# Softmax denominators of a chunked cross-attention: from small matmuls to sums on GpSimd and VectorE, with new orders of work

## The edit

The mask matmuls (`pe_den`) go, and with them two masks of the constants (1,148 of their columns). GpSimd adds the exponentials of a half in three steps, from 64 keys to 8 partial sums, before ScalarE overwrites them with the transposed ones; VectorE sums the 8 and takes reciprocals in query layout; ScalarE repeats each reciprocal 16 times (`rwide`, which uses the memory of `zT`), and four transposes replace the spreading matmuls. The transposes of the halves use other PSUM banks (2, 3 and 0, 1 in place of 1, 2 and 2, 3). The calls in the loops of TensorE, ScalarE, VectorE and GpSimd stand in a new order, and the routing on VectorE is split into `vec_group` and `vec_route`.

```diff
 def pe_av1(e, i):
     e.wait_ge(SEM["a_prT"], i + 1)
+    after(e, SEM["a_pTa"], i - 1)
 def pe_x1T(e, i):
+    e.wait_ge(SEM["a_x1"], i + 1)
+    after(e, SEM["a_pTb"], min(i, nseq))
-def pe_den(e, i):
-    e.wait_ge(SEM["a_pTb"], i + 1)
-    for n in range(NP):
-        for t in range(T):
-            for a in range(2):
-                group = 32 * (2 * t + a)
-                m = e.matmul(bank[3][group:group + 32, 0:CH],
-                             c("denmask")[:, 62 * a + 30 - 2 * n:62 * a + 62 - 2 * n],
-                             own[t][:, n, a * CH:(a + 1) * CH], start=n == 0, stop=n == NP - 1)
-    m.then_inc(SEM["p_den"], 1)
 def pe_spread(e, i):
-    e.wait_ge(SEM["v_rden"], i + 1)
-    for t in range(T):
-        for a in range(2):
-            for g in range(DK):
-                for j in range(4):
-                    m = e.matmul(bank[3][32 * j:32 * j + 32, at], c("spread")[:, dims:dims + 32], rden[:, :], ...)
+    e.wait_ge(SEM["a_rwide"], i + 1)
+    for t in range(T):
+        for hf in range(DK):
+            at = (t * DK + hf) * 8
+            m = transpose(e, bank[3][:, hf * S + t * P:hf * S + (t + 1) * P],
+                          rwide[:, at:at + 8, :].rearrange("p n d -> p (n d)"))
 def act_pTa(e, i):
     e.wait_ge(SEM["p_pTa"], i + 1)
+    e.wait_ge(SEM["g_tree"], TREE * 2 * i + 1)
 def act_pTb(e, i):
     e.wait_ge(SEM["p_pTb"], i + 1)
+    e.wait_ge(SEM["g_tree"], TREE * 2 * i + TREE + 1)
+def act_rwide(e, i):
+    e.wait_ge(SEM["v_rden"], i + 1)
+    e.activation(rwide[:, :, :],
+                 rden[:, :, :].rearrange("p n (s o) -> p (n s) o", o=1).to_broadcast([P, T * DK * 4 * 2, HD]),
+                 ACT.Copy).then_inc(SEM["a_rwide"], 1)
 def vec_rden(e, i, ch):
-    e.wait_ge(SEM["p_den"], i + 1)
-    e.reciprocal(rden[:, :], bank[3][:, 0:CH]).then_inc(SEM["v_rden"], 1)
+    e.wait_ge(SEM["g_den"], 2 * i + 2)
+    for t in range(T):
+        m = e.tensor_reduce(dsum[:, t, :, :, :].rearrange("p h j s -> p j h s"),
+                            dpart[:, t, :, :].rearrange("p (j h s) c -> p j h s c", j=4, h=DK), AX.X, ALU.add)
+    ch(m)
+    total = dsum[:, :, :, :, :].rearrange("p t h j s -> p (t h j) s")
+    e.reciprocal(rden[0:CH, :, :], total[0:CH, :, :])
+    for hh in range(2):
+        m = e.reciprocal(rden[CH:P, :, hh], total[CH:P, :, 1 - hh])
+    m.then_inc(SEM["v_rden"], 1)
+def pool_tree(e, i, half):
+    e.wait_ge(SEM[("a_sha", "a_shb")[half]], i + 1)
+    src = (sha, shb)[half][:, :, :].rearrange("p j (b c) -> p (j b) c", c=CH)
+    done = TREE * (2 * i + half)
+    after(e, SEM["g_den"], 2 * i + half)
+    e.tensor_tensor(tree[:, :, :], src[:, :, 0:32], src[:, :, 32:64], ALU.add).then_inc(SEM["g_tree"], 1)
+    e.wait_ge(SEM["g_tree"], done + 1)
+    e.tensor_tensor(tree[:, :, 0:16], tree[:, :, 0:16], tree[:, :, 16:32], ALU.add).then_inc(SEM["g_tree"], 1)
+    e.wait_ge(SEM["g_tree"], done + 2)
+    e.tensor_tensor(dpart[:, half, :, :], tree[:, :, 0:8], tree[:, :, 8:16], ALU.add)\
+        .then_inc(SEM["g_den"], 1)
```

The orders around it, one step of each loop (`name-2` is the call for sequence `t-2`):

```diff
 # TensorE, from the first transposes on
-pTa-2 gate-4 v x1T-1 pTb-2 k prT den-2 av1 av2-2 spread-2 q-1 rank-4 out2-2
+pTa-2 gate-4 v prT pTb-2 av1 x1T-1 k rank-4 av2-2 spread-2 q-1 out2-2
 # ScalarE, from the tanh of the self-attention on
-tanh pTa-2 shb-2 pr gates-4 pTb-2 x1T-1 prT row-4 num-2 k norm2-3 q-1 v
+tanh shb-2 pTa-2 gates-4 pr prT pTb-2 rwide-2 norm2-3 x1T-1 row-4 num-2 k q-1 v
 # VectorE, from the subtraction of the second half on
-shb-2 th route-4 hs1-4 choice-4 rden-2 x1 o-2 hs2-5 key-4 x2-2
+shb-2 group-4 th hs1-4 rden-2 route-4 choice-4 x1 hs2-5 o-2 key-4 x2-2
 # GpSimd
-scatterb-6 scattera-5 xc xc2-2 rs2-3 rs1
+scatterb-6 rs2-3 tree-2(0) xc tree-2(1) scattera-5 xc2-2 rs1
```

More of the change, by code:

```diff
@@ L34 @@
     "a_gb", "a_hbT", "a_hg", "a_norm", "a_num", "a_pTb", "a_pr", "a_prT", "a_q", "a_row", "a_sc", "a_sha", "a_shb", "a_tanh",
-    "a_v", "a_vo", "a_x1", "a_x1T", "a_x2", "a_x2T", "a_xbT", "a_z", "g_frs", "g_iota", "g_pow1", "g_pow2", "g_rs1",
+    "a_v", "a_vo", "a_rwide", "a_pTa", "g_tree", "g_den", "a_x1", "a_x1T", "a_x2", "a_x2T", "a_xbT", "a_z", "g_frs", "g_iota", "g_pow1", "g_pow2", "g_rs1",
     "g_rs2", "g_add", "g_xc", "g_xc2", "ld_cT", "ld_const", "ld_hs", "ld_qk", "ld_vo", "ld_w", "st_hs0", "st_hs1", "ld_wq", "ld_we", "ld_x", "ld_xT",
-    "p_av1", "p_av2", "p_den", "p_down", "p_gu", "p_hbT", "p_k", "p_out2", "p_pTa", "p_pTb", "p_prT", "p_q", "p_rank",
+    "p_av1", "p_av2", "p_down", "p_gu", "p_hbT", "p_k", "p_out2", "p_pTa", "p_pTb", "p_prT", "p_q", "p_rank",
     "p_router", "p_s1", "p_s2", "p_setup", "p_sg", "p_spread", "p_su", "p_sum", "p_tab", "p_vo", "p_x1T", "p_x2T",
     "p_xbT", "p_z", "st_zrow", "v_adr", "v_fve", "v_h1", "v_hb", "v_hb1", "v_hs", "v_key", "v_msel",
-    "v_mx", "v_mxa", "v_mxb", "v_nblk", "v_nmr", "v_o", "v_onehot", "v_own", "v_place", "v_r", "v_rden", "v_rep", "v_route",
+    "v_mx", "v_mxa", "v_mxb", "v_nblk", "v_nmr", "v_o", "v_onehot", "v_own", "v_place", "v_r", "v_rden", "v_rep", "v_route", "v_gsel",
     "v_setup", "v_sha", "v_shb", "v_sum", "v_tab", "v_ve1", "v_ve2", "v_yb", "v_zrow",
@@ L91, in constants @@
         (p[:, None] // HD % 2 == np.arange(2)[None]),
-        np.concatenate([((np.arange(62)[None] - 30) % 16 // 2 == 0) & (np.arange(62)[None] >= 30) &
-                        (p[:, None] // CH == (a + np.arange(62)[None]) % 2) for a in range(2)], axis=1),
-        np.concatenate([p[:, None] == 32 * q + np.arange(D)[None] // HD for q in range(4)], axis=1),
         np.tile(np.arange(E) * region + P + 1.0, (P, 1)),
@@ L104, in constants @@
     at, out = 0, {}
-    for name, a in zip(("ident", "before", "ones", "headmask", "denmask", "spread", "region", "upto", "number",
+    for name, a in zip(("ident", "before", "ones", "headmask", "region", "upto", "number",
                         "part", "part32", "minus", "round", "nowhere"), parts):
@@ L227, in build @@
         shb = sa("shb", [P, 4, 4 * CH])
-        rden = sa("rden", [P, CH])
+        dpart = sa("dpart", [P, T, 16, CH // 8])
+        dsum = sa("dsum", [P, T, DK, 4, 2])
+        rden = sa("rden", [P, T * DK * 4, 2])
+        rwide = zT[:, :, :].rearrange("p k (n d) -> p (k n) d", d=HD)
         num = sa("num", [P, DK, S])
+        tree = num[:, :, :].rearrange("p k (n c) -> p (k n) c", c=CH // 2)
         xc2 = [sa(f"xc2{u}", [P, T, D]) for u in range(2)]
@@ L345, in build @@
         LAST = nseq - 1
+        TREE = 2
         def live(i):
@@ L479, in pe_pTa @@
                 for j in range(4):
-                    m = transpose(e, bank[(1, 2)[hf]][:, j * P:(j + 1) * P],
+                    m = transpose(e, bank[(2, 3)[hf]][:, j * P:(j + 1) * P],
                                   sha[:, j, hf * P:(hf + 1) * P])
@@ L487, in pe_pTb, with pe_av2 @@
                 for j in range(4):
-                    m = transpose(e, bank[(2, 3)[hf]][:, j * P:(j + 1) * P],
+                    m = transpose(e, bank[(0, 1)[hf]][:, j * P:(j + 1) * P],
                                   shb[:, j, hf * P:(hf + 1) * P])
             m.then_inc(SEM["p_pTb"], 1)
-        def pe_den(e, i):
+        def pe_av2(e, i):
             e.wait_ge(SEM["a_pTb"], i + 1)
-            own = (sha[:, :, :].rearrange("p j x -> p (j x)").rearrange("p (n q) -> p n q", q=P),
-                   shb[:, :, :].rearrange("p j x -> p (j x)").rearrange("p (n q) -> p n q", q=P))
-            for n in range(NP):
-                for t in range(T):
-                    for a in range(2):
-                        group = 32 * (2 * t + a)
-                        m = e.matmul(bank[3][group:group + 32, 0:CH],
-                                     c("denmask")[:, 62 * a + 30 - 2 * n:62 * a + 62 - 2 * n],
-                                     own[t][:, n, a * CH:(a + 1) * CH], start=n == 0, stop=n == NP - 1)
-            m.then_inc(SEM["p_den"], 1)
-        def pe_av2(e, i):
             after(e, SEM["v_h1"], i - 1)
@@ L518, in pe_spread @@
         def pe_spread(e, i):
-            e.wait_ge(SEM["v_rden"], i + 1)
+            e.wait_ge(SEM["a_rwide"], i + 1)
             for t in range(T):
-                for a in range(2):
-                    for g in range(DK):
-                        at = slice(g * S + t * P + a * CH, g * S + t * P + (a + 1) * CH)
-                        for j in range(4):
-                            dims = (2 * t + a) * D + g * P + 32 * j
-                            m = e.matmul(bank[3][32 * j:32 * j + 32, at], c("spread")[:, dims:dims + 32], rden[:, :],
-                                         start=True, stop=True)
+                for hf in range(DK):
+                    at = (t * DK + hf) * 8
+                    m = transpose(e, bank[3][:, hf * S + t * P:hf * S + (t + 1) * P],
+                                  rwide[:, at:at + 8, :].rearrange("p n d -> p (n d)"))
             m.then_inc(SEM["p_spread"], 1)
@@ L783, in _ @@
                     pe_v(e, t)
[L784 to L789, removed]
                 if live(t):
@@ L792, in _ @@
```

(73 more changed lines are left out.)

## What the kernel has to compute

```python
x = layernorm(x + self_attention(x))          # theta = 0.5 + 0.2*sigmoid + 0.15*tanh + 0.1*relu, then softmax
x = layernorm(x + cross_attention(x, ctx))    # 16 heads of 16, chunks of 64 rows
x = layernorm(x + experts(x) + shared(x))     # 4 of 32 experts for each row

# cross_attention, one chunk of 64 queries against the same chunk of 64 keys:
scores = jnp.einsum('bnqhd,bnkhd->bnhqk', qh, kh) / np.sqrt(hd)
attn = jax.nn.softmax(scores, axis=-1)
out = jnp.einsum('bnhqk,bnkhd->bnqhd', attn, vh).reshape(b, seq, e)
return out @ out_proj_w.T + out_proj_b
```

## Baseline

| what | value |
|---|---|
| time, median of 3 runs | 784.87 us (783.56 to 787.07) |
| the profiled execution's own span | 818.2 us |
| TensorE busy (matmuls) | 739.3 us, 90% of the span |
| VectorE busy | 563.5 us, 69% |
| ScalarE busy | 472.0 us, 58% |
| GpSimd busy | 369.3 us, 45% |
| chain that ended last, by engine | PE 64%, DVE 12%, ACT 10%, issue 6% |

### Its profile

One profiled execution on the slowest core, in us unless ns is written; L12 is line 12 of the kernel. 1 busy time (PEld: TensorE's weight loads), 2 busy tenths in 40 slices (PEclk: granted clock), 3 DMA queues, 4 the chain that ended last, 5 costly groups with the idle time before them and its releaser, 6 DMA issues.

```text
span 818.2 us, 21719 instructions
## 1 busy us (share of the span) xinstructions
PE 739.3 (90%) x8250; PEld 625.6 (76%) x8250; DVE 563.5 (69%) x2038; ACT 472.0 (58%) x1110; POOL 369.3 (45%) x432
## 2 busy tenths in 40 slices
PE   9899999999999999999997772999999999999893
PEld 7778788888888888888876651887878787887661
DVE  4355678878887878788887574555555555556497
ACT  2666667667666766676664330566656565565034
POOL 0112212553455345434533564455555555555585
PEclk9999999999999999999998885999999999999998
DMA  6522223433343334343212324777877777772798
GB/s 250 166 98 63 77 73 91 142 120 118 110 138 124 119 98 137 124 125 99 79 67 92 108 97 132 245 256 254 252 258 259 255 259 265 250 228 105 311 422 320
DMA packets 69354, 138.83 MB, mean 170 GB/s; under 512 B 10881, under 2 KB 41089, under 8 KB 67202
## 3 DMA queue, kind: packets, MB, share of 16 engines
q1 hardware_dynamic: 56386, 102.17, 38.5%
q0 software_dynamic: 12864, 35.28, 11.4%
HBM read 89.53 MB, written 47.87 MB: 168 GB/s over the span
## 4 chain that ended last, share of the span: by engine, by line
PE 64%; DVE 12%; ACT 10%; issue 6%; another core or an unknown queue 5%; DMA 2%; POOL 1%; SPq 0%; POOLq 0%; ACTq 0%; DVEq 0%
PE banks L622 12%; PE banks L352 9%; PE banks L642 7%; PE banks L425 4%; PE banks L457 4%; PE banks L393 3%; PE banks L438 3%; PE banks L534 3%; PE banks L500 2%; PE banks L514 2%; PE banks L526 2%; PE banks L470 2%; PE banks L561 2%; DVE fst_tile L712 1%
## 5 line engine op out<-in xcount | busy, mean ns | idle before, releaser
L1472 POOL DMA_INDIRECT y<-yb_tile,idcol_tile x140 | 134.2, 958 | 123.3 <-DVE yb_tile L1311 90.6
L622 PE MATMUL banks<-spots_tile 128*128 128x128 f32 x1024 | 138.3, 279 | 4.6 <-ACT spots_tile L846 2.7
L1311 DVE SCALAR_TENSOR_TENSOR yb_tile<-banks,spots_tile 128x256 f32<-128x256 f32 x140 | 67.6, 483 | 96.2 <-PE banks L642 37.7
L622 PEld LDWEIGHTS banks<-spots_tile 128*128 128x128 f32 x1024 | 126.4, 194 | 7.1 <-ACT spots_tile L846 4.2
L1449 POOL DMA_INDIRECT routed<-row_tile,idx_tile x64 | 62.5, 977 | 72.3 <-PE banks L470 56.7
L988 ACT ACTIVATE spots_tile<-w_expert_tile 128x512 f32 x128 | 79.9, 624 | 26.3 <-DVE tab_i_tile L1286 20.1
L976 ACT ACTIVATE spots_tile<-banks 128x128 f32<-128x128 f32 x140 | 38.8, 277 | 79.4 <-PE banks L622 50.0
L642 PE MATMUL banks<-w_expert_tile,spots_tile 128*128 x256 | 78.6, 389 | 0.6 <-DVE spots_tile L1298 0.6
L1424 POOL TENSOR_TENSOR rs_tile<-ve_tile,half_neg_tile 128x2 f32<-128x2 f32 x16 | 11.1, 693 | 149.1 <-DVE ve_tile L1100 149.1
L1443 POOL DMA_INDIRECT routed<-row_tile,idx_tile x64 | 61.6, 963 | 36.5 <-issue 18.8
L352 PE MATMUL banks<-const_tile,spots_tile 128*128 128x128 f32 x292 | 59.2, 282 | 10.3 <-DVE spots_tile L1298 4.4
(11 more groups left out here) (259 smaller groups left out, 1842.5 us busy)
## 6 DMA issues: line engine op xcount, KB each, us to landing
w_early_tile<-w_expert SPq DMA_DIRECT2D x48, 384.0 KB
spots_tile<-routed SPq DMA_DIRECT2D x128, 129.0 KB
w_expert_tile<-w_expert SPq DMA_DIRECT2D x16, 768.0 KB
w_expert_tile<-y SPq DMA_DIRECT2D x12, 1024.0 KB, 17.0
cT_tile<-ctxT SPq DMA_DIRECT2D x16, 384.0 KB, 3.1
routed<-zrow_tile SPq DMA_DIRECT2D x16, 258.0 KB, 3.7
xT_tile<-xT SPq DMA_DIRECT2D x16, 256.0 KB
x_sb_tile<-x SPq DMA_DIRECT2D x16, 256.0 KB, 3.1
```

The source lines that it names most:

```text
L622: m = e.matmul(o[:, h * P:(h + 1) * P], wgu[s % WG][:, k * D + h * EI:k * D + (h + 1) * EI], xbT[s % 2][:, k * P:(k + 1) * P], start=k == ...
L1311: e.scalar_tensor_tensor(yb[s % YS][:, :], bank[6 + s % 2][:, 0:D], rowsb[s % ROWS][:, D:D + 1], rowsb[s % ROWS][:, 0:D], ALU.mult, ALU.ad ...
L1472: e.indirect_dma_start(y, bass.IndirectOffsetOnAxis(ap=idcol[n % ROWS][:, :], axis=0), yb[n % YS][:, :], None).then_inc(SEM[f"st_y{n % YS} ...
```

## Expected

TensorE was taken to bound the repeating part; 2.4 us saved a sequence less a new wait of about 2 us gave 6 to 7 us over 16, plus some 2 us at the start: 776 us, 80% range 757 to 793.

## Timing with the edit

Slower: a run takes 4.6% more time than it did.

The changed kernel takes 821.0 us (819.33 to 823.35) against 784.6 us before: ratio 1.0461, 95% interval 1.044 to 1.0482, 36 us slower.

The account below looks back on a forecast made before the run.

Parts of the forecast that it names:

- TensorE sets the pace: Repeating part: TensorE, busy 96.68 of 100 us, sets the pace; a sequence takes about 27 us.
- The work taken off TensorE, 1.7 us a sequence net: TensorE, each sequence: denominator matmuls (1.03 us) and spreading ones (1.21 us) go; four transposes add about 0.55 us.
- A wait of 0.74 us that would go: TensorE before the second half's transposes: its 0.74 us wait for ScalarE's exponential goes, as that now precedes the copy.
- A new wait of about 2 us for the probabilities: TensorE at the self-attention probabilities' transposes, now earlier: waits about 2 us for ScalarE's calls, VectorE's group choice also ahead.
- VectorE gets under a microsecond: VectorE: the change adds under a microsecond of work.
- GpSimd has room, and its sums come in time: GpSimd, busy 46.28 of 100 us: some 5.4 us of additions a sequence fit; first sums in time for the copies.
- Net gain of 0.4 us a sequence, times 16: Repeating part: 2.4 us saved less about 2 us of new wait leaves about 0.4 us a sequence, 6 to 7 us.
- 2 us at the start for smaller constants: Kernel start: smaller constants to load save some 2 us.
- The way to the other side: Probabilities 3 us or more late, TensorE waiting longer than the removed work took: near 796 us; slower given 0.23.

## Looking back

### Why the prediction was wrong

The forecast was 776 us, a gain of about 9 us; measured were 821.0 us, a loss of 36 us. The main cause is two parts of the change together. In the new order of the calls TensorE needs VectorE's results sooner than VectorE has them; and beside GpSimd's new additions five of VectorE's small operations take two to four times as long (3.15 us a sequence in place of 0.93). Take away either part and the loss is gone or nearly so. With the additions kept and the orders of TensorE, ScalarE and VectorE (and the PSUM banks) put back, the kernel took 784.1 us, 0.9992 of before; with the new order kept and the additions cut to 16 elements it took 789.6 us, 1.0043 of before.

- **TensorE sets the pace.** True of the kernel before (99.71 of 100 us busy). Not kept in mind was that the change could end that: after it TensorE is busy 91.44 of 100 us and stands for VectorE's results.
- **The work taken off TensorE, 1.7 us a sequence net.** The mechanism is right and about half of it is real: with the old orders a sequence fell from 26.53 to 25.66 us, 0.9 us, and most of the rest went into a wait of 0.69 us ahead of the self-attention's value matmuls. In the new order it only lengthened TensorE's waits.
- **A wait of 0.74 us that would go.** There was none to save: it stands in the first traced execution of before (span 818.2 us) and not in a second one (784.9 us).
- **A new wait of about 2 us for the probabilities.** Right in size, 15.8 us in seven sequences, but in part for another reason: the prediction put ScalarE's calls first and VectorE's group choice (the routing's choice of expert groups) last. In the trace ScalarE itself waits these 15.8 us, for the row maxima of theta, the mixed self-attention scores, which VectorE computes behind the group choice.
- **VectorE gets under a microsecond.** Its own new operations do: two sums of 0.276 us, reciprocals of 0.344 and 2 x 0.221, against one of 0.552 before, 0.8 us more. What the step put at nothing is what GpSimd's additions do to VectorE's other work. Five operations of the group choice, now ahead of theta and beside those additions, grew from 0.93 to 3.15 us a sequence (1.43 with the additions cut); three of them are seen to end with an addition of GpSimd. Against that, a 128x2 product behind the row maxima fell from 2.04 to 0.16 us. Busy share times the length of a sequence gives some 25.1 us of VectorE where it was 23.1 (an estimate, 0.9263 x 27.06 and 0.8698 x 26.53).
- **GpSimd has room, and its sums come in time.** True of the repeating part (63.46 of 100 us busy, and no engine waits for it from 130 to 330 us), and beside the point: what it cost was VectorE's time.
- **Net gain of 0.4 us a sequence, times 16.** This step failed most. In the repeating part it was a loss of 0.5 us (27.06 against 26.53 us): 1.7 us off, a wait of 2.3 us, and no 0.74 us to gain. And 31 of the 37 us between the two traces lie ahead of and behind the repeating part, where the forecast counted no more than the gain of a repeating step and 2 us at the start.
- **The filling: 16.5 us up to the eighth sequence.** TensorE waits 12.3 us there for the probabilities (20 to 130 us; before 1.1 us), up to 3.3 us at a time, and its clock was a mean of 0.91 from 30 to 130 us, against 0.98. With the additions cut the wait was still 10.7 us at the same clock, and the eighth sequence started 5.7 us later than before; with the old orders the wait was 1.1 us and it started 3.1 us sooner. So the wait and the clock come with the new order. The likely reason, not tested, is that in the first steps little other work stands ahead of the probabilities to cover the wait.
- **The drain: 14.3 us after the last sequence has started.** The rank matmuls of the routing, moved ahead of the context matmuls, held TensorE for 5.43 and 7.90 us; the forecast did not speak of them. With that call put back the drain shortened by 6.8 us and the kernel took 809.4 us. The rest does not go with the orders of the three engines alone: with all of them put back the drain was still 8.7 us longer than before, with TensorE waiting for the shared expert's product on VectorE and for the repeated reciprocals.
- **2 us at the start for smaller constants.** Nothing: the second sequence starts at 26.28 us, before at 26.09.
- **The way to the other side** was named (probabilities late by more than the work removed), and the repeating part went that way. But 796 us stand for about 0.7 us in each of 16 sequences, with nothing for the first and last steps.

Moving single calls back does not repair it. With the group choice behind theta the kernel took 829.6 us, and with the rank matmuls moved back as well 813.4 us: each time a wait of 15 to 17 us in seven sequences turned up at another matmul that needs VectorE. What stays open: how the 25 us between the kernel with the rank moved back (809.4 us) and the one with all three orders put back (784.1 us) divide between TensorE's and ScalarE's order and VectorE's, and how much of the filling's loss is the wait and how much the lower clock that came with it.

### What to carry to other kernels

Before trading work of a full engine for work of one that looks 85% busy, add up what the second engine will do in one step, including the time its small operations stand still beside another engine; when that sum nears the step, the first engine may come to wait for the second, and moving single calls only moved that wait here. An order meant for the steady step has to be checked in the first and the last steps too: 31 of the 37 us were lost there, and a call put ahead of others in one engine's loop holds up all that stands behind it. And look for a wait in a second trace before putting it into a sum.

### What the runs showed of the hardware

An operation of VectorE as small as 128x8 took 0.73 us on average beside GpSimd's additions, in place of 0.17 before and 0.25 with the additions cut. Three such operations, read one by one, ended within 0.1 us of an addition of GpSimd. VectorE's search for the largest values (MAX8, 128x8) took 0.153 us, and 0.154 before. The same was there before the change: in the second trace of before, a 128x2 product on VectorE (`nmx`) took 2.04 us on average, against 0.16 us after the change. One of them ran from 237.25 to 239.56 us, beside four 128x256 additions of GpSimd that ended at 239.53.

```profile
L1090 DVE TENSOR_TENSOR nmx_tile<-mx_tile,tenth_neg_tile 128x2 f32<-128x2 f32 x8 | 16.3, 2038 | 0.3
```

It cost the kernel before no matmul time that shows: TensorE was busy 99.71 of 100 us. In that order it computes the keys before it needs the probabilities.
